# A recommendation tower with a cross network on one core: two small GpSimd writes, each waited for, behind most of the gathers

### What does this kernel compute?

```python
e  = stack([tbl_f[ids[:, f]] for f in range(26)], axis=1)       # b, 26, 32
x1 = einsum('bik,bjk,hij->bhk', e,  e, W1) + b1[None, :, None]
x2 = einsum('bik,bjk,hij->bhk', x1, e, W2) + b2[None, :, None]
z  = sum(concatenate([x1, x2], axis=1), axis=-1)                # b, 256
h  = concatenate([z, dense_ctx], axis=1)
h  = maximum(h @ W_top1 + b_top1, 0)
h  = maximum(h @ W_top2 + b_top2, 0)
y  = h @ W_top3
```

### What was edited?

Behind a gather GpSimd writes 64 zeros into a small buffer of its own and waits until that write has raised a semaphore, twice. The first 8 gathers of tile 0 are left out, so 258 of the 266 gathers are followed by such a pair. Nothing reads the buffer.

```diff
+REST, RESTS, EARLY = 64, 2, 8
...
+        rest = sb("rest", [1, REST])
...
-        progress = sem("progress")
+        progress, rested = sem("progress"), sem("rested")
...
+            rests = []
+
             def gather(t, paced_by, marks):
...
                     eng.indirect_dma_start(
                         emb[n][:, f * K:(f + 1) * K], None, tables[f],
                         bass.IndirectOffsetOnAxis(ap=idx[:, t * F + f:t * F + f + 1], axis=0),
                     ).then_inc(gathered[n][f // HF], 16)
+                    behind = (t > 0 or j >= EARLY) * RESTS
+                    for _ in range(behind):
+                        taken = len(rests)
+                        eng.memset(rest[:, :], 0.0).then_inc(rested, 1)
+                        rests.append(t)
+                        eng.wait_ge(rested, taken + 1)
```

### What did one profiled run look like?

One profiled execution on the slowest core, in us unless ns is written; L12 is line 12 of the kernel. 1 busy time (PEld: TensorE's weight loads), 2 busy tenths in 40 slices (PEclk: granted clock), 3 DMA queues, 4 the chain that ended last, 5 costly groups with the idle time before them and its releaser, 6 DMA issues.

```text
span 518.3 us, 13690 instructions
## 1 busy us (share of the span) xinstructions
PE 490.8 (95%) x5314; PEld 483.3 (93%) x5314; DVE 452.9 (87%) x1253; ACT 260.0 (50%) x528; POOL 377.4 (73%) x275
## 2 busy tenths in 40 slices
PE   3998889769999999999999999999999999999987
PEld 2898879769999999999999999999999999999987
DVE  6698988579999999997989899998999899998642
ACT  6876644364636463636444554545364636364401
POOL 5778977888788888887878878887888787840000
PEclk9999899889999999999999999999999999999999
DMA  6542042312131314131222322121213131000000
GB/s 204 163 82 40 9 46 30 47 26 45 29 48 21 48 21 46 22 44 25 37 30 30 38 26 42 24 43 18 43 22 43 23 43 26 10 9 2 1 0 3
DMA packets 30925, 19.58 MB, mean 38 GB/s; under 512 B 5171, under 2 KB 30326, under 8 KB 30761
## 3 DMA queue, kind: packets, MB, share of 16 engines
q1 hardware_dynamic: 22377, 14.73, 11.6%
q0 software_dynamic: 8512, 4.38, 11.5%
HBM read 19.08 MB, written 0.01 MB: 37 GB/s over the span
## 4 chain that ended last, share of the span: by engine, by line
PE 71%; DVE 15%; DMA 5%; POOL 4%; issue 4%; ACT 1%; SPq 0%; DVEq 0%; POOLq 0%; ACTq 0%
PE psum L869 29%; PE psum L891 16%; PE psum L910 9%; DVE work L637 6%; PE psum L933 4%; POOL emb L385 4%; PE psum L955 4%; DMA emb<-in_tbl,idx 4%; DVE onehot L465 4%; PE psum L885 3%; PE psum L822 2%; DMA t_area<-in_L_rec_W 2%; DVE embT L619 1%; PE psum L815 1%; DVE ids_left L460 1%
## 5 line engine op out<-in xcount | busy, mean ns | idle before, releaser
L385 POOL DMA_INDIRECT emb<-in_tbl,idx x266 | 374.7, 1409 | 84.0 <-issue 63.7
L869 PE MATMUL psum<-diag,work 128*109 128x108 f32 x2048 | 210.9, 263 | 11.2 <-DVE work L637 8.8
L869 PEld LDWEIGHTS psum<-diag,work 128*109 128x109 f32 x2048 | 204.9, 179 | 11.9 <-DVE work L637 9.4
L739 ACT COPY t_area<-psum 109x432 f32<-109x432 f32 x256 | 132.8, 520 | 123.5 <-PE psum L869 121.7
L637 DVE TENSOR_TENSOR work<-embT 128x32 f32<-128x32 f32 (+12 forms) x416 | 129.2, 384 | 0.0
L723 ACT COPY diag<-embT 32x416 f32<-32x416 f32 x128 | 69.9, 546 | 19.7 <-DVE embT L619 18.1
L891 PE MATMUL psum<-t_area,v 128*128 128x128 f32 x608 | 70.5, 275 | 0.0
L891 PEld LDWEIGHTS psum<-t_area,v 128*128 128x128 f32 x608 | 69.2, 192 | 0.0
L910 PE MATMUL psum<-table_parts,onehot 125*128 125x96 bf16 x1350 | 63.8, 208 | 3.1 <-ACT v L710 1.7
L910 PEld LDWEIGHTS psum<-table_parts,onehot 125*128 125x128 bf16 x1350 | 61.6, 99 | 4.3 <-DVE onehot L465 2.4
L465 DVE TENSOR_SCALAR onehot<-ids_left 125x1280 bf16<-125x1280 bf16 (+1 forms) x150 | 58.0, 457 | 0.5
(11 more groups left out here) (103 smaller groups left out, 461.1 us busy)
## 6 DMA issues: line engine op xcount, KB each, us to landing
ids_all<-in_short_ids SPq DMA_DIRECT2D x15, 625.0 KB
emb<-in_tbl,idx POOLq DMA_INDIRECT x266, 3.7
t_area<-in_L_rec_W SPq DMA_DIRECT2D x1, 1664.0 KB, 8.8
work<-in_W_top SPq DMA_DIRECT2D x2, 512.0 KB, 11.7
onehot<-in_tbl SPq DMA_DIRECT2D x5, 156.2 KB
onehot<-in_tbl SPq DMA_DIRECT2D x5, 125.0 KB
t_area<-in_L_rec_W SPq DMA_DIRECT2D x1, 338.0 KB, 3.3
idx<-in_ids SPq DMA_DIRECT2D x4, 52.0 KB, 1.9
```

The lines of the kernel that those rows point to most:

```text
L385: eng.indirect_dma_start(emb[n][:, f * K:(f + 1) * K], None, tables[f], bass.IndirectOffsetOnAxis(ap=idx[:, t * F + f:t * F + f + 1], axis=0),
L739: nc.scalar.copy(dst, src).then_inc(t_out, 1)
L869: last = nc.tensor.matmul(dst[:, :, c * TS:(c + 1) * TS], pairs[:, half, g % HALF, c, :], diag[:, g, :, :], start=True, stop=True)
```

### How long did it take before?

| | us |
|---|---|
| time, median of 3 (lowest to highest) | 522.58 (519.62 to 524.48) |
| the profiled execution's own time | 520.06 |
| its span | 518.3 |
| TensorE busy | 490.8 (95%) |
| VectorE busy | 452.9 (87%) |
| GpSimd busy | 377.4 (73%) |
| ScalarE busy | 260.0 (50%) |

### What was predicted before the run?

The prediction took GpSimd, full from first gather to last, to bound the kernel. 522.6 us before, plus 258 x 0.55 = 142 us for the pairs, minus 5 us of tail, gave about 660 us, range 605 to 715.

### What happened to the run time?

The kernel now needs 38.6% more time.

The changed kernel takes 720.06 us (median of 10 executions, 713.39 to 725.41), the kernel before beside it 520.25 us: a ratio of 1.386 (95% interval 1.379 to 1.393), 200 us more. Times are medians of all executions, while ratios leave out slow ones (over 1.5% above the fastest), so a ratio is not always the quotient of two medians. The forecast was 660 us with a range of 605 to 715: the direction was right, the size was not.

What follows compares the result with a forecast made beforehand.

Steps and rivals of the forecast that it cites:

- GpSimd has no slack: From first gather to last, GpSimd runs without a break: 374.7 + 84.0 = 458.7 us of the 518.3 us span.
- The stalls stay: Gathers meeting VectorE's pair products still take 4.06 us, ending 0.82 us after them, since VectorE's work there is unchanged.
- The price of a pair: Two writes and waits behind each of 258 gathers: 0.55 us likeliest, 0.44 to 0.68 us, adding 142 us.
- The way to the other side: Gathers' excess is mostly waiting that the pairs replace; time stays about 522 us (chance within 1%: 0.05).
- The tail shrinks by a few us: Behind the last gather, TensorE has had time to catch up, so the tail shortens; 5 us taken off the sum.

### Why the prediction had the direction right and the size wrong

The cause of the 200 us is that GpSimd waits, behind each gather, until a write of its own has landed. With the same writes, but with each wait for a write long landed, the kernel took 539.2 us in place of 720.1; so the writes themselves cost 21 us and the waiting 181 us. About half of the waiting, 88 us, is a delay that had been hidden: a gather with a count starts 0.72 us or more after GpSimd's sequencer, on whose rows waits and no-operations stand in the profile, has passed the wait for TensorE's count and the no-operation behind it. In the kernel before the sequencer passed these 13.5 us ahead of the gather (median), which hid the delay; in the changed kernel it passed them only once the second write had ended, at all 232 gathers with a count. With them removed and the pairs left, the kernel took 632.1 us; removed from the kernel before, they changed nothing (ratio 1.001). The other half lies in the pairs and the gaps behind them: in the profiles of the runs at 632.1 and 539.2 us, writes with the gaps inside a pair differ by 44 us (134.0 and 89.9) and the gaps before gathers by 45 us (89.4 and 44.2).

- **GpSimd has no slack: right.** The prediction read from 374.7 us of gathers and 84.0 us of 0.30 us gaps that GpSimd runs without a break, though it is called 73% busy. What the change put on it came out at the end almost whole: the last gather starts 202.4 us later, and the span is 200.0 us longer.
- **The stalls stay: right, within 9 us.** A gather that meets VectorE's pair products took 4.17 us after the change and 4.06 us before, and the excess of gathers and writes over their shortest spans is 115 us after and 124 us before. VectorE's work hasn't changed (453.0 us busy, 452.9 before). The Trainium skill (GPSIMD Engine Reference, section Specifications) says that GpSimd shares its SBUF interfaces with VectorE and that instructions of VectorE with two SBUF inputs contend; the pair products are such, and the trace agrees, with gathers of over 4 us beside them where the shortest takes 0.94 us.
- **The price of a pair, 0.55 us, at most 0.68: wrong, and this is the step that failed.** It measured 202.8 / 258 = 0.79 us. Without a count it costs less than the 0.44 us forecast as the least: two writes of 0.14 us, 0.06 us between them where 0.24 was assumed, and a gap of 0.27 us that replaces the 0.30 us one, 0.31 us in all. With a count, as at 232 gathers, it costs 0.84 us: the gap grows to 0.80 us. The sum had no term for that growth of 0.53 us; it put the counts at nothing.
- **What hid the dear part.** The prediction saw the gap of 0.30 us with a count as without one, and took from it only that the count had been reached. It also meant that the sequencer had passed the wait and the no-operation long before, so that nothing showed of what follows them. A wait for one's own last write ends that: the trace shows the no-operation 0.02 us behind the second write, and the gather 0.72 us later. With the no-operation alone removed, the wait for the count came between the two writes, 0.22 us earlier, and the gather again 0.72 us after it; the gap was 0.58 us and the time 670.6 us. The Trainium skill (Perfetto Trace Analysis, section Sequencer Loop) says that the sequencer pushes an engine's instructions into a queue where they wait, and executes control instructions itself. The trace agrees: the no-operations have rows of the sequencer's, and in the kernel before they ran many gathers ahead of the engine.
- **The way to the other side,** that the pairs would only take the place of time lost in the gathers anyway, didn't come about: the gathers' busy time fell by 48.7 us, but 39.8 us of stalls came back in the writes.
- **The tail shrinks by a few us: right.** It went from 58.9 to 56.5 us. TensorE had caught up by 10 us of work (44.3 us busy behind the last gather in place of 54.4), at a granted clock of 0.89 there in place of 1.00.

Left open: what fills the 0.72 us between the sequencer's last instruction and the gather, why gathers at two fixed places of a tile (the 2nd and the 13th in most) started 0.2 to 0.4 us later still, with the counts and without them, and whether the three slots of the run with older waits had a share in its gain.

### What carries over to other kernels?

Before adding a wait to an engine, look at how far its sequencer is ahead of it: waits and no-operations that leave no gap may be hidden rather than free, and a wait for the engine's own last instruction brings them out (0.53 us here for a gather with a count). If the order is needed only because a buffer is reused, a few slots and a wait for an older write keep it at a small part of the price (21 us in place of 200). And an engine's busy share says nothing of its slack: sum busy time and gaps, as with the 73% here that filled the stretch from the first gather to the last.

### What did the runs show of the hardware?

A write of 64 elements in one partition took GpSimd 0.141 us at the least; a second write that waited for the first started 0.06 us after it, and with older waits the pair overlapped to 0.23 us. A gather behind a write that was not waited for started after 0.15 us, sooner than behind another gather (0.30 us). Behind a count's wait or its no-operation on GpSimd's sequencer a gather started 0.72 us later at the soonest, in the changed kernel as in the run without the no-operation, and without the counts the same 0.72 us stood behind the wait for the transposes. GpSimd's sequencer ran up to 27.4 us ahead of the gathers in the kernel before.
